# Attention scores as float32r stacks of two paired heads, exponentials over two banks, and the row maxima of twelve heads ahead of the attention

### What does this kernel compute?

```python
def _L0_cond_ref(x, t, ...):
    def _attention(x, W_q, W_k, W_v, W_o):            # 16 heads of 16
        q, k, v = split(x @ W_q.T), split(x @ W_k.T), split(x @ W_v.T)
        attn = softmax(scale * einsum('bnqd,bnkd->bnqk', q, k), axis=-1)
        return einsum('bnqk,bnkd->bnqd', attn, v) ... @ W_o.T
    x = x + a_alpha * _attention(_ada_rmsnorm(x, ...), W_q, W_k, W_v, W_o)
    return x + f_alpha * _swiglu(_ada_rmsnorm(x, ...), gate_w, hidden_w, out_w, out_b)

def _L1_cond_ref(x, cond, norm_w, up_w, down_w):      # "geglu" below
    h = rmsnorm(x) * scale
    val, gate = split(h @ up_w.T)
    h = val * gelu(gate)                              # 512 x 1024
    return quantized(h) @ quantized(down_w).T + x

x = _L0_cond_ref(...); x = _L1_cond_ref(...)
x = _L2_cond_ref(...)                                 # x + low-rank update with weights made from cond
x = _L3_cond_ref(...)                                 # layernorm, bias, scale
```

### Which lines change?

q and k are split into two float32r parts in place of three bfloat16 parts, stacked in three times 16 rows, with the row maximum in two further rows. Two heads share the partitions: one from row 0, one from row 64, and their two matmuls go one after the other to the two row halves of TensorE (`tile_position`) and to neighbouring banks. One exponential covers both banks (1024 columns), and one reduction the row maxima of both heads. `maxima_lead` covers twelve heads instead of eight, with one pair of banks (6 and 7) between batches; the other four heads come in the first eight steps of attention, one unit (a pair and a token tile) per step. The norm of the next batch begins two steps later. The row maxima are split in two by GpSimd instead of in three by VectorE. The diff, cut to its core:

```diff
-STACKED = ((0, 0, 1, 1, 0, 2), (0, 1, 0, 1, 2, 0))
+STACKED = ((0, 0, 1), (0, 1, 0))
+HALF = P // 2
+PAIRS = HEADS // 2
+GP = G // 2
-LEAD = 8
+LEAD = 12
+UNITS = (1,) * 8
+ROWS_AT = {10: 3}
...
 def batch_order(f, b):
-    take(attn, LEAD)
+    take(attn, 10)
     nn = f["norm_next"](n) if more else idle(0)
     alternate(6, (attn, 1), (nn, 1))
     run(nn)
-    take(attn, HEADS - LEAD - 6)
...
-    lead = f["maxima_lead"](n, (6, 7)) if more else idle(0)
+    lead = f["maxima_lead"](n, (6,)) if more else idle(0)
...
-    alternate(4 * FC - 8, (ffn, 1), (lead, 1))
+    alternate(2 * FC - 4, (ffn, 1), (lead, 1), (ffn, 1))
...
-    alternate(2, (l1, 2), (lead, 2))
-    alternate(4, (l1, 2), (lead, 1))
+    alternate(6, (l1, 2), (lead, 2))
...
-        QS = sb("QS", [P, HEADS, T], BF16, big)
-        KS = sb("KS", [P, HEADS, T], BF16, big)
+        QS = sb("QS", [P, PAIRS, T], F32R, big)
+        KS = sb("KS", [P, PAIRS, T], F32R, big)
...
 def tensor(pe):
+            def maxima(b, pair, t, k):
+                bank(k)
+                bank(k + 1)
+                for e in range(2):
+                    rows = slice(HALF * e, HALF * e + STACK)
+                    pe.matmul(psum[:, k + e, :], QS[rows, pair, t * P:(t + 1) * P], KS[rows, pair, :], start=True, stop=True,
+                              tile_position=(HALF * e, 0)).then_inc(*max_summed.up(b, (pair, t, e)))
+                free[k] = free[k + 1] = max_reduced.at(b, (pair, t))
+
             def maxima_lead(n, banks):
-                for h in range(LEAD):
+                for pair in range(LEAD // 2):
                     for t in range(TT):
...
+                        k = banks[(pair * TT + t) % len(banks)]
+                        maxima(n, pair, t, k)
+                        if pair and pair % GP == 0 and t == 2:
+                            rows_turned(n, pair // GP - 1, k)
                         yield
...
-                def scores(step, j):
+                def scores(step, i):
                     g, kc = divmod(step, G)
-                    h, k = G * g + j, ring()
+                    pair, k = GP * g + i, 4 + 2 * i
...
                     bank(k)
+                    bank(k + 1)
+                    for e in range(2):
+                        rows = slice(HALF * e, HALF * e + STACK + 2)
+                        pe.matmul(psum[:, k + e, :], KS[rows, pair, kc * P:(kc + 1) * P], QS[rows, pair, :], start=True,
+                                  stop=True, tile_position=(HALF * e, 0)).then_inc(*scored.up(b, (step, 2 * i + e)))
+                    free[k] = free[k + 1] = exped.at(b, (step, i))
...
                     scores(step, 0)
+                    if count:
+                        maxima(b, *next(later), 0)
                     scores(step, 1)
...
                     if step:
                         products(step - 1)
...
 def scalar(act):
             def qk_next(n, half, banks):
...
                     act.activation(QT[:, wq, 0, :], psum[:, banks[wq], :], ACT.Copy).then_inc(*qt_high.up(n, (half, wq)))
-                    act.wait_ge(*qt_rest.at(n, (half, wq)))
-                    act.activation(QT[:, wq, 1, :], QR[:, :], ACT.Copy).then_inc(*qt_middle.up(n, (half, wq)))
...
-                    act.activation(PR[:, step % 2, j, :], psum[:, ring(), :], ACT.Exp,
-                                   scale=SOFTMAX_SCALE).then_inc(*exped.up(b, (step, j)))
+                    act.activation(PR[:, step % 2, 2 * i:2 * i + 2, :], psum[:, 4 + 2 * i:6 + 2 * i, :], ACT.Exp,
+                                   scale=SOFTMAX_SCALE).then_inc(*exped.up(b, (step, i)))
...
 def vector(dve):
+            def maxima(b, pair, t, k):
+                dve.wait_ge(*max_summed.at(b, (pair, t, 1)))
...
+                g, i = divmod(pair, GP)
+                dve.tensor_reduce(NM[:, g, t, 2 * i:2 * i + 2], psum[:, k:k + 2, :], AX.X, ALU.max,
+                                  negate=True).then_inc(*max_reduced.up(b, (pair, t)))
 
             def maxima_lead(n, banks):
-                part = idle(0)
-                for h in range(LEAD):
+                for pair in range(LEAD // 2):
                     for t in range(TT):
-                        dve.wait_ge(*lead_summed.at(n, (h, t)))
-                        dve.tensor_reduce(NM[:, h // G, t:t + 1, h % G], psum[:, banks[(h * TT + t) % len(banks)], :], AX.X,
-                                          ALU.max, negate=True).then_inc(*lead_reduced.up(n, (h, t)))
...
+                        maxima(n, pair, t, banks[(pair * TT + t) % len(banks)])
                         yield
```

More of the change, by code:

```diff
@@ L104, in first_batch_order @@
     f["rows"]()
-    lead = f["maxima_lead"](0, tuple(range(8)))
+    lead = f["maxima_lead"](0, (0, 2, 4, 6))
     for n in range(5):
         f["split_weight"](n)
-        take(lead, 8)
+        take(lead, 5)
     run(lead)
@@ L544, in qk_next @@
                     mm.then_inc(*qk_summed.up(n, (half, wq)))
-                    free[bk] = qt_rest.at(n, (half, wq))
+                    free[bk] = qt_low.at(n, (half, wq))
                     yield
@@ L576, in maxima_lead @@
             def maxima_lead(n, banks):
-                for h in range(LEAD):
+                for pair in range(LEAD // 2):
                     for t in range(TT):
[L579 to L588, removed]
+                        if t == 0 and pair % (PAIRS // 2) == 0:
+                            pe.wait_ge(*stacks_loaded[pair // (PAIRS // 2)].at(n))
+                        k = banks[(pair * TT + t) % len(banks)]
+                        maxima(n, pair, t, k)
+                        if pair and pair % GP == 0 and t == 2:
+                            rows_turned(n, pair // GP - 1, k)
@@ L594, in attention @@
             def attention(b):
-                def scores(step, j):
+                def scores(step, i):
                     g, kc = divmod(step, G)
-                    h, k = G * g + j, ring()
-                    if kc == 0 and j == 0:
-                        pe.wait_ge(*stacks_loaded[h // 8].at(b))
+                    pair, k = GP * g + i, 4 + 2 * i
+                    if kc == 0 and i == 0:
+                        pe.wait_ge(*stacks_loaded[g // 2].at(b))
                         pe.wait_ge(*max_stored.at(b, g))
                     bank(k)
[L603 to L617, removed]
+                    bank(k + 1)
[4 more added lines that the diff above has]
+                    free[k] = free[k + 1] = exped.at(b, (step, i))
                 def products(step):
@@ L639, in group_turned @@
                     free[k] = on_made.at(b, g)
+                later = iter(units[LEAD // 2 * TT:])
                 for step in steps:
                     g, kc = divmod(step, G)
+                    count = UNITS[step] if step < len(UNITS) else 0
+                    if step == 0:
+                        pe.wait_ge(*stacks_loaded[1].at(b))
+                        if b == 0:
+                            pe.wait_ge(*ones_stored.at(0))
                     scores(step, 0)
+                    if count:
+                        maxima(b, *next(later), 0)
                     scores(step, 1)
[L645 to L649, removed]
                     if step:
                         products(step - 1)
[L652 to L656, removed]
+                    if kc == 1 and g:
+                        group_turned(g - 1, 2)
+                    if step in ROWS_AT:
+                        rows_turned(b, ROWS_AT[step], 2)
+                    if count > 1:
+                        maxima(b, *next(later), 0)
                     yield
@@ L948, in rows_made_ @@
                 act.wait_ge(*max_turned.at(b, g))
-                act.activation(MR[:, :], psum[0:3 * G, k, :].bitcast(BF16)[:, 0:T], ACT.Copy).then_inc(*max_rows.up(b, g))
+                act.activation(MR[:, :], psum[0:2 * G, k, :], ACT.Copy).then_inc(*max_rows.up(b, g))
             def maxima_lead(n, banks):
-                for h in range(LEAD):
+                for pair in range(LEAD // 2):
                     for t in range(TT):
-                        if h >= G and h % G == 1 and t == 1:
-                            rows_made_(n, h // G - 1, banks[(h * TT + t + 1) % len(banks)])
+                        if pair and pair % GP == 0 and t == 2:
+                            rows_made_(n, pair // GP - 1, banks[(pair * TT + t) % len(banks)])
                         yield
@@ L961, in attention, with exps @@
             def attention(b):
[L962 to L970, removed]
+                def exps(step, i):
+                    if i == 0 and step >= 2:
                         act.wait_ge(*mixed.at(b, step - 2))
-                    act.wait_ge(*scored.at(b, (step, j)))
-                    act.activation(PR[:, step % 2, j, :], psum[:, ring(), :], ACT.Exp,
-                                   scale=SOFTMAX_SCALE).then_inc(*exped.up(b, (step, j)))
+                    act.wait_ge(*scored.at(b, (step, 2 * i + 1)))
```

(107 more changed lines are left out.)

121 lines of the change are left out of this document (43 added, 78 removed).

### What did one profiled run look like?

How to read it: one execution, slowest core, us unless ns; L and a number is a source line. 1 busy time by engine, 2 the same in 40 slices (tenths; PEclk the granted TensorE clock), 3 DMA queues, 4 the chain that set the end, 5 groups by cost and what they waited for, 6 DMA issues and landing times.

```text
span 1399.1 us, 17953 instructions
## 1 busy us (share of the span) xinstructions
PE 1159.2 (83%) x6538; PEld 732.0 (52%) x6538; DVE 944.6 (68%) x1824; ACT 678.1 (48%) x1129; POOL 149.2 (11%) x169
## 2 busy tenths in 40 slices
PE   5359898989898988988898989899889888885652
PEld 4113765367634864476537763576347642763442
DVE  6685676757775677577665767577757764454797
ACT  1347336742576247734673367534762467234320
POOL 1500100010001000010001000100001000101355
PEclk9679999999999999999999999999999999997765
DMA  3940413140422242042304132314203330013411
GB/s 79 274 104 1 86 54 76 48 85 18 85 75 46 41 102 75 1 86 68 105 6 86 35 70 73 60 26 102 75 18 69 84 78 1 18 34 100 128 59 62
DMA packets 73576, 94.18 MB, mean 67 GB/s; under 512 B 8424, under 2 KB 64392, under 8 KB 73232
## 3 DMA queue, kind: packets, MB, share of 16 engines
q1 hardware_dynamic: 71728, 85.69, 25.4%
q0 software_dynamic: 1760, 7.34, 1.7%
HBM read 69.51 MB, written 23.10 MB: 66 GB/s over the span
## 4 chain that ended last, share of the span: by engine, by line
PE 60%; DVE 22%; ACT 11%; issue 4%; DMA 2%; POOL 0%; SPq 0%; POOLq 0%; ACTq 0%; DVEq 0%
PE psum L724 9%; PE psum L627 9%; PE psum L603 8%; PE psum L701 6%; PE psum L779 5%; PE psum L732 4%; PE psum L614 4%; PE psum L584 3%; PE psum L785 2%; ACT PR L973 2%; PE psum L509 2%; PE psum L764 2%; PE psum L542 2%; DVE y L1479 2%; DVE NM L1259 2%
## 5 line engine op out<-in xcount | busy, mean ns | idle before, releaser
L973 ACT ACTIVATE PR<-psum 128x512 f32<-128x512 f32 x512 | 273.0, 598 | 89.0 <-PE psum L603 81.7
L1259 DVE TENSOR_REDUCE NM<-psum 128x1 f32<-128x512 f32 x256 | 169.3, 684 | 42.8 <-PE psum L584 42.8
L603 PE MATMUL psum<-QS,KS 99*128 99x512 bf16 x512 | 171.2, 393 | 17.9 <-ACT PR L973 10.3
L1275 DVE TENSOR_REDUCE NM<-psum 128x2 f32<-128x1024 f32 x128 | 151.8, 1222 | 38.7 <-PE psum L614 38.2
L603 PEld LDWEIGHTS psum<-QS,KS 99*128 99x128 bf16 x512 | 47.2, 99 | 185.9 <-ACT PR L973 133.8
L627 PE MATMUL psum<-PR,VA 128*32 128x512 f32 x1024 | 136.4, 605 | 0.7 <-ACT PR L973 0.7
L1524 POOL TENSOR_SCALAR rms<-ss 128x2 f32<-128x2 f32 x48 | 12.8, 267 | 1102.3 <-DVE ss L1153 1101.7
L584 PE MATMUL psum<-KS,QS 96*128 96x512 bf16 x256 | 100.3, 411 | 32.9 <-DMA KS<-qk_parts 17.3
L1008 ACT ACTIVATE SG<-psum 128x512 f32<-128x512 f32 x64 | 38.3, 598 | 166.1 <-PE psum L732 166.1
L779 PE MATMUL psum<-WUP_high,Hh 128*128 128x512 f32 x256 | 110.7, 432 | 0.0
L779 PE MATMUL psum<-WUP_low,Hh 128*128 128x512 f32 x256 | 102.1, 399 | 0.0
(11 more groups left out here) (199 smaller groups left out, 2545.8 us busy)
## 6 DMA issues: line engine op xcount, KB each, us to landing
HW<-in_hyper SPq DMA_DIRECT2D x32, 512.0 KB, 3.8
qk_parts<-QT SPq DMA_DIRECT2D x32, 384.0 KB, 5.0
QS<-qk_parts SPq DMA_DIRECT2D x96, 128.0 KB, 4.2
KS<-qk_parts SPq DMA_DIRECT2D x96, 128.0 KB, 4.0
XA<-in_x SPq DMA_DIRECT2D x8, 512.0 KB, 4.9
X<-in_x SPq DMA_DIRECT2D x8, 512.0 KB, 3.9
mid<-X SPq DMA_DIRECT2D x8, 512.0 KB, 2.7
x<-mid SPq DMA_DIRECT2D x8, 512.0 KB, 4.4
```

The costliest lines, as they stand in the source:

```text
L603: pe.matmul(psum[:, k, :], KS[0:STACK + 3, h, kc * P:(kc + 1) * P], QS[0:STACK + 3, h, :], start=True, stop=True).then_inc(*scored.up(b, ( ...
L973: act.activation(PR[:, step % 2, j, :], psum[:, ring(), :], ACT.Exp, scale=SOFTMAX_SCALE).then_inc(*exped.up(b, (step, j)))
L1259: dve.tensor_reduce(NM[:, h // G, t:t + 1, h % G], psum[:, banks[(h * TT + t) % len(banks)], :], AX.X, ALU.max, negate=True).then_inc(*lea ...
L1275: dve.tensor_reduce(NM[:, h // G, 2 * i:2 * i + 2, h % G], psum[:, 2 * i:2 * i + 2, :], AX.X, ALU.max, negate=True).then_inc(*max_reduced. ...
```

### How long did it take before?

| what | value |
|---|---|
| time, median of 3 | 1399.46 us (1399.31 to 1405.43) |
| profiled execution | 1400.91 us, span 1399.1 us |
| TensorE busy | 1159.2 us (83%) |
| VectorE busy | 944.6 us (68%) |
| ScalarE busy | 678.1 us (48%) |
| GpSimd busy | 149.2 us (11%) |
| granted TensorE clock, mean | 0.928 |
| attention of one batch, 541.0 to 586.5 us | 45.5 us: TensorE 43.5, VectorE 30.8, ScalarE 36.1 busy |
| swiglu of one batch, 603.0 to 646.0 us | 43.0 us: TensorE 42.3, VectorE 29.6, ScalarE 13.3 busy |
| most of a geglu, 668.0 to 691.0 us | 23.0 us: TensorE 19.4, VectorE 13.4, ScalarE 14.9 busy |

### Faster or slower?

The changed kernel takes 1607.93 us (median of four runs, 1596.09 to 1621.81) against 1400.16 us for the kernel before. The kernel is slower by some 14%, outside the predicted range on the slow side. The profiled execution took 1596.09 us with a span of 1594.3 us, 195.2 us more than the span before.

The account below looks back on a forecast made before the run. Attention was taken as bound by TensorE in a batch's first eight steps and ScalarE in its last eight, the changed geglu by waits on one bank pair: 1399 - 72 + 119 - 21 = 1425 us, range 1380 to 1465.

Parts of the forecast that it names:

- The ring: In the geglu, one bank pair makes a half tile's steps follow one another: 6.6 us, where halves start 3.9 us apart today.
- second pair: In the geglu, the later of two row-maxima units after a half tile, sent once VectorE reduced the first: 0.35 us.
- the geglu term: Geglu of seven batches: six halves lose 16 us, a row transposition 1 us; 17 us a batch, 119 us in all.
- a lower clock: In the geglu, a lower clock after the waits would add to the 119 us; no size given.
- the gain in attention: Attention: a step costs about 2.05 us while TensorE keeps up, some 9 us less in each of eight batches, 72 us.
- the 21 us of savings outside attention: Shorter splitting of q and k and fewer swiglu matmuls give back perhaps 3 us a batch, 21 us.

### Why was the prediction right about the direction and wrong about the size?

The prediction was 1425 us, within 1380 to 1465, slower; the kernel takes 1608 us. The main cause of the measured outcome is the geglu of the seven batches that prepare a next one: 37.2 us before, 64.3 us after, 190 of the 195 us by which the profiled span grew. Twelve paired units of row maxima stand in it and share one pair of PSUM banks, so that TensorE, which runs in order, stands still until VectorE has reduced the unit before. With only the order of these units changed, so that the reduction comes ahead of VectorE's work on the half tile, the kernel took 1528.5 us: 75 us less for the same work.

**The ring was right.** The prediction let the steps of a half tile of the geglu follow one another, up matmuls, multiply, maximum, addition or quantizing, reduction, second pair, and put them at 6.6 us. In the one half of the six shown that ran at full clock throughout and held no row transposition it measures 6.8 us, against 3.8 before in the mean (six halves in 23.0 us). That VectorE simply had too much to reduce is not it: with 64 of 512 keys in these units, reductions of 0.28 us instead of 1.21, six halves still took 40.0 us.

The Trainium skill, page "TensorE: Matmul & The Clock Gate", section "The mechanism", states that matmuls start and end strictly in program order. This case's trace agrees: the up matmuls did not pass the second pair that was held for 2.02 us ahead of them.

**The first step that failed is the size of the geglu term: 119 us forecast, 190 measured.** That a lower clock would add to it was written and not priced. Three of the six halves shown ran at the lower level of TensorE's clock, eight up matmuls in 3.3 to 3.6 us in place of 1.84 to 1.95, after waits of 3.16 us, of 2.36 us, and of 2.03 and 0.74 us; they took 8.4 to 8.7 us. Against 6.8 that is 1.8 + 1.6 + 1.9 = 5.3 us a batch, 37 us in seven. The half with the row transposition took 8.1 us (1.3 more, of which 1 was forecast), another 7.2 (0.4 more), and 6.8 in place of 6.6 is 1.2 us in six halves. Two of the seven geglus, of 66.9 and 69.4 us where the others took 62.7 to 62.9, had the lower level in more of their halves and add 11 us in all. The mean granted clock of the six halves fell from 1.00 to 0.86.

**The second failed step is the start, which the sum left out.** The first attention begins at 107.6 us instead of 86.15. The chain of waits of the changed kernel up to there (start us, us, what), cut:

```profile
54.68 18.88 DMA qk_parts<-QT
...
75.80 4.76 DMA KS<-qk_parts
...
80.60 0.84 PE psum L577 x2
...
86.21 0.59 ACT MR L943
86.79 3.52 ACT WUP_high L878
90.33 4.42 DVE WUP_low L1098
94.76 4.53 DVE NM L1218 x4
```

The units of heads 8 to 11 wait for the second half of k, whose store to DRAM takes 18.9 us while the weights are being loaded, and on ScalarE and VectorE the splitting of the last weight (86.79 and 90.33) stands behind the copy of the maxima's rows (86.21); before the change ScalarE split it at 67.7 us, ahead of that copy. With eight heads ahead in the otherwise changed kernel the start was still at 103.3 us, so taking the units of heads 8 to 11 out is worth 4 us. There too the splitting begins only at 87.0 us, behind the copy of the rows at 86.4, which waits for an earlier transfer of rows that SyncE issues after the second half's store of 19.6 us. That the rest is this order of the copy and the splitting is read from these chains and was not tried alone.

**The third failed step is the gain in attention: 72 us forecast, 16 measured in seven batches.** The prediction let ScalarE bind at 2.05 us in every step. In the attention from 458.8 to 501.4 us that holds only for the clean steps, where the starts of the products are 1.9 to 2.25 us apart. The first steps run at the lower level of the clock (granted 0.50 from the geglu's tail on), 3.16 us from the first products to the second; the step in which ScalarE also copies the first group's output takes 3.2; steps that transpose an output or the rows 2.25 to 2.5; at step 12 TensorE waits 1.47 us for the rows that are stored two steps earlier, and at the end 1.50 us for the norm that the change starts two steps later. With the rows turned one step earlier and the norm put back (both at once, and with 64 of 512 keys and the new order in the geglu's units), the kernel took 1487.6 in place of 1509.3 us, 2.2 us less in each attention.

**The fourth failed step is the 21 us of savings outside attention.** The way from attention to the swiglu did become shorter (1.5 us a batch), but the swiglu became longer (2.1 us a batch): one of its slices takes 5.46 us in place of 5.13, with four matmuls of row maxima in it as before. As float32r pairs on the two row halves they cost more there than unpaired in bfloat16. Together the four steps, 71 us in the geglu, 21.5 at the start, 52 in attention (the last batch's 4 us included) and 26 outside, make up the miss: the span was to grow by 26 us and grew by 195.

The Trainium skill, page "TensorEngine Tiling (Array Packing)", section "Theoretical Speedup", gives up to 2x for a contraction of at most 64 rows. The trace does not show it in the swiglu: the slice with two pairs is 0.33 us longer than the slice with four single matmuls. In the changed kernel's attention, where pair follows pair, the next operation starts 0.66 us after the first of two pairs (483.59 to 484.25), 0.17 us a matmul, where the up matmuls of as many columns follow each other at 0.23. The same page's "Key Properties" say that a change of the tiling mode drains the engine, which would fit; no run here separates the drain. Nor does one separate the weight loads, which take 212 ns in the mean for a float32r pair's matmuls of the row maxima and took 101 ns in bfloat16.

**What lay under the ring.** Even with 64 of 512 keys in these units, and in the good order, the geglu is 51.1 us, 13.9 more than before. In the batch shown, TensorE waits 6.34 us there for the k of heads 8 to 11, and 3.4 us more go in the half behind the wait, at the lower clock. So reordering alone could not bring the geglu back to 37.2 us: twelve heads ahead need data that are not there yet. Nor was eight heads ahead an answer in the changed kernel: it took 1603.4 us; attention then holds two units a step with one pair of banks and grows from 42.6 to 58.7 us (a step takes 5.25 us). The two-bank exponentials occupy four banks in attention; what a second pair of banks for the maxima would bring was not tried.

### What carries over to other kernels?

When buffers are merged into larger ones (two banks per unit, one unit in flight), look at what each engine has in its program between two uses of the same buffer: the round trip through the other engine was paid here even when the work on the buffer took 0.28 us. Price the clock of TensorE with it, from a stretch of the same trace in which it waited: behind such waits the matmuls took up to twice as long here, in three of six halves. And when work is moved ahead, look where its operands land and what it passes on each in-order engine, in the first iteration too.

### What did the runs show of the hardware that was not expected?

- A swiglu slice that holds two pairs of float32r matmuls of 48 rows on the two row halves of TensorE, between matmuls on the whole array, took 5.46 us; with four bfloat16 matmuls of 96 rows one by one it took 5.13 us.
- In these geglus waits of about 2 to 6 us were followed by matmuls at half the clock in many halves but not in all: after 3.16, 2.36 and 6.34 us eight up matmuls took 3.3 to 3.6 us, after 2.69 and 2.75 us 1.95 us.
- A store of 512 KB to DRAM that takes 5.1 us in the median took 18.9 us in the first batch, beside the loading of the weights. Before the change the stores of 384 KB took up to 15.6 us there.
